# Second graph layer of a fused graph and experts kernel: centred weights, reordered engines, POOL paused for normalised rows

## The chip, the cores and the metric

One core of a Trainium2 chip runs the whole program. The metric is device time in microseconds (us), from a launch's start to its end, of this one core. Five engines work side by side, each on its own ordered queue, and wait for each other by semaphores: PE (matrix products and transposes, into PSUM), DVE, ACT and POOL (elementwise work; POOL on SBUF alone), and SP, which here issues DMAs.

## The reference, cut to what matters

x has 512 rows of 128. Four layers follow each other, each added to x, each reading a layer normalisation of x:

```python
x = x + L0_gnn(layernorm(x), h_neigh, adj, ...)      # attention with 8 heads over 512 neighbours
x = x + L0_ffn(layernorm(x), W1, b1, Wg, bg, Wd, bd) # 8 experts, each row takes the best one
x = x + L1_gnn(layernorm(x), adj, Wq, Wk)            # the stage that is changed
x = x + L1_ffn(layernorm(x), Wg, bg, W1, b1, W2, b2) # 8 experts, the best two by softmax

def L0_ffn(xf):                      # the layer whose results feed the changed stage
    H = gelu(xf @ W1 + b1)
    probs = softmax(H @ Wg + bg)
    e = argmax(probs)
    return probs[e] * (H @ Wd[e] + bd[e])

def L1_gnn(f, adj, Wq, Wk):          # f = layernorm(x)
    Qn = f @ Wq.T / max(norm(f @ Wq.T), 1e-4)
    Kn = f @ Wk.T / max(norm(f @ Wk.T), 1e-4)
    att = softmax(where(adj > 0, Kn @ Qn.T, -9e15))
    prop = att @ f                   # rows without a neighbour: prop = f
    return 0.5 * prop + 0.5 * f
```

Queries and keys are divided by their lengths, so a factor on a row of f cancels there (up to the bound 1e-4): only the centring of the rows matters to them, not their scaling.

## The kernel before

The 512 rows lie in four tiles (t = 0 to 3) of 128. All fp32 products of the expert layers are made of three products of rounded parts, high and low (three_terms, line 1365); splitting the second layer's weights into these parts is POOL's long work (split(c), line 419: 24 chunks, a pair of subtractions for each, for the first 13 also the rounding; ACT rounds the others, high_part, line 600).

Nothing plans the order: each engine's program is written out by hand, one block for each engine (SP line 344, POOL 401, ACT 521, DVE 777, PE 1163). An instruction that waits holds up all that stands behind it on its engine. A PSUM bank is used in turn by several steps, and some waits only guard such a reuse.

*First layers, up to the hidden layer.* PE's loop over eight head pair steps (line 1352) weaves further steps in, by the table woven (line 1345): at (6, 0) attended_back(0), which transposes the attention's rows, at (6, 2) project_out(0). ACT's exponentials (line 554) pace this loop. DVE then adds the residual (first_rows, line 871), takes the statistics of two tiles (statistics and variances, lines 792 and 798), POOL raises the variance to the power -1/2 (power, line 412, ln2a for tiles 0 and 1, ln2b for 2 and 3), DVE scales the rows (first_rows_normed, line 883) and PE transposes them (rows_back, line 1307). POOL does power ln2a, a small weight, chunks 8 to 15, power ln2b, the four diagonal matrices diag (line 502), chunks 16 to 20, power f0, chunks 21 to 23, power f1 and the rest.

*Experts of the first expert layer.* For a tile, PE sums bias and products for 4 experts in one PSUM bank and for the other 4 in a second (experts_tile, line 1391; experts_by_part, line 1410, for tiles 0 and 2). The logits of two tiles (logits, 1469) are copied by ACT (logits_copy, 587), transposed (logits_back, 1481); DVE adds high part, low part and bias and finds the maximum (first_logits, 950), its number (top_numbers, 937) and the gates (first_gates, 959), with an exp on ACT between (logits_function, 591). combine(t, half) (line 977) then adds gate times expert to x2, four experts in a chain of four instructions.

*Second graph layer.* For each tile DVE takes the statistics and writes the centred rows (rows_centred, 1001) and, when POOL's power is there, the scaled rows f_sb (rows_normed, 1007). PE transposes the centred rows (features_back, 1442), ACT copies them (features_copy, 671), PE multiplies with the weights of keys and queries, side by side in wkq (keys_queries, 1450: keys and queries with the rows on partitions, and the queries once more transposed), ACT takes the sums of squares (lengths, 675), DVE applies the bound (bound, 990), POOL takes the power -1/2 (norms, 432), ACT scales the keys (keys_normed, 684), PE transposes them (keys_back, 1461) and ACT copies (keys_copy, 689). attention(j, bank, cols) (line 1488) multiplies, with the mask added by a product with the identity; ACT takes the exponential (attend, 694); own_features and propagate (1496, 1500) sum att @ f with a column of twos for the denominator. keep_warm(count, bank) (line 1168) issues matmuls of zeros that nobody reads.

PE's order around the change (lines 1511 to 1519):

```python
experts_by_part(2, 1, [(2, logits, 1), (3, features_back, 0), (3, logits_back, 1)])
experts_tile(3, [(0, keys_queries, 0), (2, features_back, 1), (4, keys_queries, 1), (4, keys_back, 0),
                 (7, features_back, 2)])
keys_back(1)
keys_queries(2)
keep_warm(6, 2)
keys_back(2)
```

The tuples name a step that is issued behind that piece of the experts' products. The key tiles 0 to 2 are attended first (old), tile 3 later (new); tiles 0 and 1 close their sums together, then 2 and 3 together. DVE adds 0.5 f + x2 and the sums, takes statistics, and the scaled rows go through PE, ACT (high part) and DVE (low part, line 1064) into hidden(0) (line 1568), the first expert's hidden layer, by halves of two tiles.

*Second expert layer.* PE runs hidden(e) and expert_out(e); DVE splits the hidden values and weighs the outputs (split_hidden 1067, weigh 1109), POOL adds them up (add_part, 438). Behind the last split DVE adds the last expert's bias row to tiles 2 and 3 (rows_added, lines 1135 and 1136) and then weighs expert 6.

Of the kernel before, what the change touches and what calls it, by code (L numbers as in the profile page):

```python
# [10 lines left out]
ALU = mybir.AluOpType  # L11
# [28 lines left out]
def _place(table, sizes):  # L40
    at = 0
    for name, size in sizes:
# [8 lines left out]
N_LATE = _place(LATE, [("wo", D), ("w1", HID), ("wg0", KT * E), ("wkq", 2 * D), ("wg1", E), ("b2T", E), ("sel", E * P)])  # L51
ROWS = {}
N_ROWS = _place(ROWS, [("bv", 2 * P), ("bo", D), ("bg0", E), ("bg1", E), ("iota", E), ("b2", D)])
# [12 lines left out]
          ("ln4a", 2), ("ln4b", 2)]  # L66
# [24 lines left out]
TILE_BANK = [4, 0, 2, 0]  # L91

def build(nc, x, adj, early, late, rows, ones, bd, chunks, out):
# [16 lines left out]
    with ExitStack() as ctx:  # L112
# [95 lines left out]
        diag = xbo  # L208
        proj_hi = h_hi[:, 0:2, :]
# [44 lines left out]
        def tok(t):  # L254
# [10 lines left out]
            xc_made lone_made diag_made f_tr f_copied kq_mm q_copied kq_ss kq_max kq_root kq_normed kq_tr  # L265
            kq_copied at2_mm exp2 pv2 x3_made xT4_tr xT4_hi xT4_lo y_half h_mm h_act h_hi_s h_hi_a
            h_lo_s y_mm acc_tr lg1_mm lg1_d lg1_tanh gate1 w_tr w_st wb_mm wb_made
            part_made acc_made fin_tr out_made power_in power_out split w1_high w1_made chain_v pool_chain
            zeroed zeroed_k zeroed_w wg_hi wg_made wg1_hi wg1_made bd_hi bd_made ld_bd lg1_copied lg1_tr
            fs_made lg0_copied lg0_tr warmed stat_made w_hi_a xbo_made""".split()  # L270
# [8 lines left out]
        old, new = slice(0, (T - 1) * P), slice((T - 1) * P, N)  # L279
# [122 lines left out]
        def _(pool):  # L402
# [8 lines left out]

            def power(name):
# [6 lines left out]
            def split(c):  # L419

                hi, lo, raw = weights(c)
                if c < EARLY_CHUNKS:
                    wait_chunk(pool, c)
                    nc.gpsimd.tensor_scalar(hi, raw, 1.0, 0.0, ALU.mult, ALU.add).then_inc(S["pool_chain"], 1)  # L424
                    pool.wait_ge(S["pool_chain"], c + 1)
                else:
                    pool.wait_ge(S["w_hi_a"], c - EARLY_CHUNKS + 1)
# [41 lines left out]
            for n in range(T):  # L469
                nc.gpsimd.tensor_tensor(v_sb[:, n, :], v_sb[:, n, :], r_("bv"), ALU.add).then_inc(S["v_biased"], 1)  # L470
            for c in range(WD_CHUNKS):
# [3 lines left out]
            nc.gpsimd.tensor_scalar(w1_hi, l_("w1"), 1.0, 0.0, ALU.mult, ALU.add).then_inc(S["w1_high"], 1)  # L475
            pool.wait_ge(S["w1_high"], 1)
# [10 lines left out]
            nc.gpsimd.tensor_scalar(wg_st[:, :, 0:E], wg, 1.0, 0.0, ALU.mult, ALU.add).then_inc(S["wg_hi"], 1)  # L487
            pool.wait_ge(S["wg_hi"], 1)
# [3 lines left out]
            nc.gpsimd.tensor_scalar(wg1_st[:, 0:E], l_("wg1"), 1.0, 0.0, ALU.mult, ALU.add).then_inc(S["wg1_hi"], 1)  # L492
            pool.wait_ge(S["wg1_hi"], 1)
# [1256 lines left out]
```

## Time and profile before

| what | us |
|---|---|
| timed runs, device time | 164.58, 165.45, 165.68 (median 165.45) |
| profiled execution, device time | 164.19 |
| its span, first to last instruction | 162.3 |
| busy in the span: PE, DVE, ACT, POOL | 148.6, 115.5, 94.5, 85.9 |
| mean granted clock of PE | 0.996 of full speed |

The profile is of one execution; its numbers are us from the span's start unless marked ns. An instruction has an engine, a line of the kernel (L1166 is the helper mm through which nearly all matmuls go), an operation and its tiles, out<-in. A bracket behind it says how long its engine stood idle before it and what ended that. Some tiles share their memory, and the profile uses the first name: diag shows as xbo, the second layer's probabilities as big.

### The profile page before, as it was taken

How to read it: one execution, taken by the hardware profiler on the slowest of the kernel's cores; microseconds unless marked ns; L12 is line 12 of the kernel's file. 1: busy time of each engine (PE TensorE's matmuls, PEld its weight loads, DVE VectorE, ACT ScalarE, POOL GpSimd, SP SyncE). 2: the span in 40 equal slices, each digit the busy share in tenths (PEclk: the TensorE clock that was granted, in tenths of full speed). 3: DMA queues.
4: the chain of work that ended last, by engine and by line, in shares of the span. 5: the costliest groups of instructions: out<-in, count | busy, mean ns of one | idle time of the engine just before them, and what ended most of it. 6: DMA issues, size and time to landing. Idle time of an engine off the chain costs nothing.

```text
span 162.3 us, 2610 instructions
## 1 busy us (share of the span) xinstructions
PE 148.6 (92%) x841; PEld 108.5 (67%) x842; DVE 115.5 (71%) x334; ACT 94.5 (58%) x183; POOL 85.9 (53%) x121
## 2 busy tenths in 40 slices
PE   7797999999999999989988688989999999999971
PEld 2255666465876688767756356948788888888871
DVE  3778798775852435899939801573998799998994
ACT  3376758456799943491154354616894967876800
POOL 8879999689989999995813202110000033113020
PEclk9999999999999999999999999999999999999998
DMA  5985758992006780000000000000000000000002
GB/s 174 358 255 152 171 168 297 309 320 100 2 0 188 244 274 11 0 0 4 2 0 0 0 0 0 4 0 0 0 0 0 6 2 0 0 0 0 0 4 65
DMA packets 6925, 12.61 MB, mean 78 GB/s; under 512 B 1088, under 2 KB 1984, under 8 KB 6848
## 3 DMA queue, kind: packets, MB, share of 16 engines
q1 hardware_dynamic: 6208, 11.83, 23.9%
q0 software_dynamic: 288, 0.30, 0.8%
q10 hardware_dynamic: 416, 0.33, 0.7%
q8 instruction: 7, 0.11, 0.3%
q14 instruction: 6, 0.05, 0.1%
HBM read 10.22 MB, written 0.26 MB: 65 GB/s over the span
## 4 chain that ended last, share of the span: by engine, by line
PE 73%; DVE 12%; ACT 5%; DMA 3%; issue 2%; POOL 2%; ACTq 0%; DVEq 0%; POOLq 0%
PE ps L1166 68%; DVE x L981 3%; DMA q_st<-h_lo 2%; DVE x L1129 2%; DMA x_sb<-in_x 2%; DVE ps L844 2%; ACT part L582 1%; POOL root L416 1%; PE ps L1232 1%; DVE stats L794 1%; DVE xn L812 1%; ACT L598 1%; ACT big L561 1%; ACT maskT L544 1%; PE ps L1290 1%
## 5 line engine op out<-in xcount | busy, mean ns | idle before, releaser
L445 POOL TENSOR_TENSOR o_sb<-o_sb,part 128x512 f32<-128x512 f32 x5 | 6.9, 1382 | 40.8 <-DVE part L1115 34.8
L844 DVE CUSTOM_DVE_ANT_0 ps<-ps,mask 128x512 f32<-128x512 f32 x32 | 22.0, 704 | 6.5 <-PE ps L1166 6.3
L748 ACT ACTIVATE big<-ps,early_sb 128x512 f32<-128x512 f32 x32 | 20.8, 684 | 8.6 <-PE ps L1166 8.5
L561 ACT ACTIVATE big<-ps 128x1024 f32<-128x1024 f32 x16 | 16.4, 1027 | 6.8 <-PE ps L1166 6.5
L1166 PE MATMUL ps<-q_st,k_st 128*128 128x256 f32 x64 | 18.4, 374 | 0.0
L1166 PE MATMUL ps<-maskT,identb 128*128 128x512 bf16 (+2 forms) x38 | 14.1, 372 | 1.4 <-DMA q_st<-h_lo 0.5
L1166 PE MATMUL ps<-k_st,q_st 96*128 96x512 f32 x32 | 14.2, 459 | 0.9 <-DVE mx L844 0.7
L1078 DVE TENSOR_TENSOR h_lo<-big,h_hi 128x512 fp32r<-128x512 f32 x16 | 12.6, 811 | 1.1 <-ACT h_hi L756 0.8
L1166 PE MATMUL ps<-w_hi,h_hi 128*128 128x512 f32 x32 | 13.2, 412 | 0.0
L1166 PEld LDWEIGHTS ps<-q_st,k_st 128*128 128x128 f32 x64 | 12.5, 195 | 0.9
L1078 DVE TENSOR_TENSOR w_hi<-big,w_hi 128x512 fp32r<-128x512 f32 x16 | 12.4, 811 | 0.5 <-ACT w_hi L756 0.3
L1166 PE MATMUL ps<-w_lo,h_hi 128*128 128x512 f32 x32 | 12.5, 392 | 0.0
L981 DVE SCALAR_TENSOR_TENSOR x<-ps,gate,x 128x128 f32<-128x128 f32 x32 | 11.2, 350 | 0.9
L416 POOL TENSOR_TENSOR root<-base,minus_half 128x2 f32<-128x2 f32 (+2 forms) x9 | 6.2, 689 | 9.7 <-DVE base L805 9.7
L1166 PE MATMUL ps<-w_hi,h_lo 128*128 128x512 f32 x32 | 11.2, 396 | 0.0
L435 POOL TENSOR_TENSOR rs<-rs,minus_half 128x2 f32<-128x2 f32 x4 | 3.3, 826 | 14.0 <-DVE rs L997 14.0
L428 POOL TENSOR_TENSOR w_lo<-w_raw,w_hi 128x256 fp32r<-128x256 f32 x12 | 9.1, 760 | 1.0
L429 POOL TENSOR_TENSOR w_lo<-w_raw,w_hi 128x256 fp32r<-128x256 f32 x12 | 9.0, 748 | 0.0
L1166 PEld LDWEIGHTS ps<-k_st,q_st 96*128 96x128 f32 x32 | 5.9, 188 | 4.2 <-issue 1.5
L1166 PEld LDWEIGHTS ps<-maskT,identb 128*128 128x128 bf16 x39 | 3.8, 97 | 7.2 <-issue 2.6
L1166 PE MATMUL ps<-big,v_sb 128*32 128x256 f32 x128 | 8.6, 385 | 0.0
L424 POOL TENSOR_SCALAR w_hi<-w_raw 128x512 fp32r<-128x512 f32 x12 | 7.6, 637 | 1.5 <-DMA w_raw<-in_chunks 1.5
(253 smaller groups left out, 402.2 us busy)
## 6 DMA issues: line engine op xcount, KB each, us to landing
w_raw<-in_chunks SPq DMA_DIRECT2D x12, 256.0 KB, 6.8
adj_sb<-in_adj SPq DMA_DIRECT2D x4, 256.0 KB, 4.1
k_raw<-in_chunks SPq DMA_DIRECT2D x4, 256.0 KB, 3.2
big<-in_chunks SPq DMA_DIRECT2D x4, 256.0 KB, 4.0
late_sb<-in_late SPq DMA_DIRECT2D x1, 984.0 KB, 8.0
sel<-late_sb SPq DMA_DIRECT2D x1, 512.0 KB, 9.8
q_raw<-in_chunks SPq DMA_DIRECT2D x2, 256.0 KB, 4.4
early_sb<-in_early SPq DMA_DIRECT2D x1, 387.0 KB, 3.3
```

The lines of the kernel that those rows point to most:

```text
L416: nc.gpsimd.tensor_tensor(root[:, a:b], base[:, a:b], minus_half[:, 0:b - a], ALU.pow)\
L424: nc.gpsimd.tensor_scalar(hi, raw, 1.0, 0.0, ALU.mult, ALU.add).then_inc(S["pool_chain"], 1)
L428: nc.gpsimd.tensor_tensor(lo[:, half_cols(0)], raw[:, half_cols(0)], hi[:, half_cols(0)], ALU.subtract)
L429: nc.gpsimd.tensor_tensor(lo[:, half_cols(1)], raw[:, half_cols(1)], hi[:, half_cols(1)], ALU.subtract)\
L435: nc.gpsimd.tensor_tensor(rs[:, t, :], rs[:, t, :], minus_half[:, 0:2], ALU.pow)\
L445: nc.gpsimd.tensor_tensor(acc[:, :], acc[:, :], part[:, e % 2, :], ALU.add).then_inc(S["acc_made"], 1)
L561: nc.scalar.activation(big[:, 2 * h:2 * h + 2, :], ps[:, b:b + 2, :], ACT.Exp, scale=DH ** -0.5)\
L748: nc.scalar.activation(whole[:, c, :], ps[:, (c + 1) % 4, :], ACT.Gelu, bias=e_("fb1", i, E * KT)).then_inc(S["h_act"], 1)
L844: nc.vector.tensor_tensor_reduce(out=ps[:, n % 2, :], in0=ps[:, n % 2, :], in1=mask[:, t, :], scale=1.0, scalar=-3e38, op0=ALU.add, op1=AL ...
L981: ins = nc.vector.scalar_tensor_tensor(out=x2[:, t, :], in0=ps[:, TILE_BANK[t] + half, (e % EH) * D:(e % EH + 1) * D], scalar=gate[:, t, e ...
L1078: nc.vector.tensor_tensor(low[:, c, :], whole[:, c, :], high[:, c, :], ALU.subtract)\
L1166: return nc.tensor.matmul(out_, lhsT, rhs, start=start, stop=stop, skip_group_check=True)
```

## The change

What it does, part by part:

- *Centred weights.* POOL makes identity - 1/128 (centre), PE multiplies it with wkq at (6, 0) ahead of attended_back(0), ACT copies the product over wkq. features_back then transposes x2 itself and waits for combine alone.
- *POOL.* It pauses behind power ln2a and ln2b until DVE has written the normalised rows. It takes over the scaled rows f_sb (rows_normed) and the sum 0.5 f + x2 (kept), a tile at a time, each behind that tile's power; the rest of its order moves around them.
- *First expert layer's gates.* The logits' bias goes in by ACT's copy; PE adds high and low parts by a product with sum8 in place of the transposes; DVE reads the sums from PSUM.
- *ACT.* The table of exp is loaded by a dummy exp behind the last rounding of chunks; logits_copy(1) goes behind features_copy(0) and lengths(0).
- *DVE.* It takes tile 2's and 3's statistics behind combine(3, 1). The last rows of tiles 0 and 1, of 2 and of 3 are finished in three groups.
- *PE.* Steps of the graph layer move forward into the experts' products; the last four experts of tile 3 are made two and two (last_experts), the second pair in bank 3; keys and queries alternate between two banks; attention is cut into ten pieces (ATTEND); keep_warm(6, 2) goes, keep_warm(9, 3) becomes keep_warm(4, 2) and keep_warm(3, 2); the transposes of the last rows and hidden(0) interleave.
- *Tail.* The bias rows of the last expert are added behind the second layer's gates, ahead of the loop over experts 2 to 7.

```diff
@@ POOL @@
             power("ln2a")
+            pool.wait_ge(S["ln2"], 2)
...
             for c in range(WD_CHUNKS, 16):
                 split(c)
             power("ln2b")
+            pool.wait_ge(S["ln2"], 4)
...
+            def rows_normed(t):
+                name = f"f{t}"
+                a = POWER[name][0]
+                pool.wait_ge(S["power_out"], POWER_NO[name] + 1)
+                nc.gpsimd.tensor_scalar(f_sb[:, t, 0:D], x2[:, t, :], mv[:, t, 0:1], root[:, a:a + 1],
+                                        ALU.subtract, ALU.mult).then_inc(S["fr"], 1)
+            def kept(t):
+                pool.wait_ge(S["fr"], t + 1)
+                if t == 0:
+                    pool.wait_ge(S["wkq_mm"], 1)
+                then(nc.gpsimd.tensor_scalar(xf[:, t, :], f_sb[:, t, 0:D], 0.5, 0.0, ALU.mult, ALU.add))
+                nc.gpsimd.tensor_tensor(xf[:, t, :], xf[:, t, :], x2[:, t, :], ALU.add).then_inc(S["fs_made"], 1)
             for c in range(16, 21):
                 split(c)
             power("f0")
-            for c in range(21, N_CHUNKS):
-                split(c)
+            rows_normed(0)
+            kept(0)
+            split(21)
+            split(22)
             power("f1")
+            rows_normed(1)
+            kept(1)
             norms(0)
+            split(23)
             norms(1)
             power("f2")
+            rows_normed(2)
+            kept(2)
             norms(2)
             power("f3")
+            rows_normed(3)
             norms(3)
+            kept(3)
@@ ACT @@
             high_part(23)
-            logits_copy(1)
+            act.wait_ge(S["h0_act"], 2 * KT)
+            act.wait_ge(S["warmed"], 2)
+            nc.scalar.activation(warm[:, :], warm[:, :], ACT.Exp).then_inc(S["warmed"], 1)
...
             features_copy(0)
             lengths(0)
+            logits_copy(1)
+            features_copy(1)
             logits_function(1)
-            features_copy(1)
             keys_normed(0)
             lengths(1)
             keys_copy(0)
             keys_normed(1)
+            keys_copy(1)
             features_copy(2)
-            keys_copy(1)
             lengths(2)
             keys_normed(2)
+            attend(0)
+            attend(1)
+            features_copy(3)
             keys_copy(2)
...
@@ DVE @@
-            rows_centred(0)
+            rows_statistics(0)
             combine(1, 0)
-            rows_normed(0)
             combine(1, 1)
-            rows_centred(1)
+            rows_statistics(1)
             first_logits(1)
-            top_numbers(range(2, 4))
+            first_tops(1)
+            bound(0)
             first_gates(1)
-            bound(0)
             combine(2, 0)
-            rows_normed(1)
+            bound(1)
             combine(2, 1)
-            bound(1)
-            rows_centred(2)
             combine(3, 0)
-            rows_normed(2)
             combine(3, 1)
+            rows_statistics(2)
             bound(2)
-            rows_centred(3)
-            scaled(x2, f_sb, [T - 1], f"f{T - 1}", S["fr"])
-            bound(T - 1)
-            dve.wait_ge(S["fr"], T)
-            nc.vector.scalar_tensor_tensor(out=xf[:, :, :], in0=f_sb[:, :, 0:D], scalar=0.5, in1=x2[:, :, :],
-                                           op0=ALU.mult, op1=ALU.add).then_inc(S["fs_made"], 1)
+            rows_statistics(3)
+            bound(3)
...
+            last_rows(0, [0, 1], 0, "ln4a")
+            last_rows(1, [2], 1, "ln4b")
             scaled(x3, xn, [0, 1], "ln4a", S["ln4"])
+            last_rows(2, [3], 6, "ln4c")
...
             weights_split()
+            dve.wait_ge(S["gate1"], 1)
+            for t in (2, 3):
+                last = rows_added(t, last_weight(t), r_("b2"))
+            then(last)
             for e in range(2, E):
...
-            rows_added(2, last_weight(2), r_("b2"))
-            then(rows_added(3, last_weight(3), r_("b2")))
             weigh(E - 2)
@@ PE @@
+            def centre_weights():
+                pe.wait_ge(S["ld_late"], 16)
+                pe.wait_ge(S["centre_made"], 1)
+                pe.wait_ge(S["o_normed"], 2)
+                mm(ps[:, 7, 2 * P:4 * P], centre, l_("wkq")).then_inc(S["wkq_mm"], 1)
...
-            experts_by_part(2, 1, [(2, logits, 1), (3, features_back, 0), (3, logits_back, 1)])
-            experts_tile(3, [(0, keys_queries, 0), (2, features_back, 1), (4, keys_queries, 1), (4, keys_back, 0),
-                             (7, features_back, 2)])
-            keys_back(1)
-            keys_queries(2)
+            experts_by_part(2, 1, [(1, features_back, 0), (2, keys_queries, 0), (2, logits, 1), (3, features_back, 1),
+                                   (3, logits_back, 1)])
+            experts_tile(3, [(0, keys_queries, 1), (2, keys_back, 0)])
+            last_experts(0, [(1, keys_back, 1), (2, features_back, 2)])
+            last_experts(1, [(1, keys_queries, 2)])
-            keep_warm(6, 2)
+            pe.wait_ge(S["combined"], 6)
+            pe.wait_ge(S["kq_copied"], 2)
+            attention(0)
+            attention(1)
+            features_back(3)
             keys_back(2)
-            pe.wait_ge(S["kq_copied"], last_tile)
-            attention(0, 2, old)
-            features_back(last_tile)
-            attention(1, 3, old)
-            keys_queries(last_tile)
-            attention(2, 4, old)
+            keys_queries(3)
+            pe.wait_ge(S["kq_copied"], 3)
+            attention(2)
...
```

## Rows read from the trace of the kernel before

**Rows 1.** The page, part 4: the chain that ended last, by engine, share of the span
```profile
PE 73%; DVE 12%; ACT 5%; DMA 3%; issue 2%; POOL 2%; ACTq 0%; DVEq 0%; POOLq 0%
```

**Rows 2.** Table by stage: us, busy us of PE, PEld, DVE, ACT, POOL; clock
```profile
80.00:100.00 20.00, 15.93 (x79) 11.42 (x80) 10.95 (x47) 9.37 (x36) 4.87 (x8) 1.00 0.00 0
...
125.00:150.00 25.00, 25.00 (x109) 20.25 (x109) 22.78 (x35) 19.23 (x32) 5.62 (x4) 1.00 0.00 1
```

**Rows 3.** Chain of waits, 81 to 94 us: start, us, what
```profile
82.16 1.28 ACT L598
...
91.73 0.36 DVE x L981
...
92.35 0.77 POOL rs L435
```

**Rows 4.** PE's timeline, 66 to 112 us: start, us, instruction, [idle before]
```profile
72.03 0.72 PE L1166 MATMUL ps<-bd_st,sel 128*128 128x512 f32 x2 [0.58 <-ACT part L582]
...
85.91 0.67 PE L1166 MATMUL ps<-late_sb,xT 128*128 128x256 f32 x2 [1.48 <-issue]
...
88.59 0.39 PE L1166 MATMUL ps<-w_hi,h_lo 128*128 128x512 f32 x1
...
93.57 0.33 PE L1467 MATMUL ps<-early_sb,big 128*128 128x128 f32 x1 [1.76 <-ACT big L686]
```

**Rows 5.** Timelines of DVE, POOL and PE, 122 to 162 us
```profile
126.64 0.75 DVE L1115 SCALAR_TENSOR_TENSOR o_sb<-ps,late_sb,w_raw 128x512 f32<-128x512 f32 x1 [1.48 <-ACT w_raw L760]
...
153.73 1.65 DVE L1129 SCALAR_TENSOR_TENSOR x<-rows_sb,gate,x 128x128 f32<-128x128 f32 x2
...
153.94 1.29 POOL L445 TENSOR_TENSOR o_sb<-o_sb,part 128x512 f32<-128x512 f32 x1 [6.08 <-DVE w_hi L1078]
...
156.22 1.14 PE L1166 MATMUL ps<-w_v,w_hi 128*128 128x256 f32 x8 [0.91 <-DVE part L1115]
```

**Rows 6.** PE's timeline around the keys and queries of tile 0
```profile
80.51 0.59 PE L1166 MATMUL ps<-late_sb,xT 128*128 128x256 f32 x2
...
81.08 0.47 PE L1166 MATMUL ps<-w_hi,h_hi 128*128 128x512 f32 x1
```

**Rows 7.** ACT's timeline in the first attention, 44 to 48 us
```profile
45.35 1.04 ACT L561 ACTIVATE big<-ps 128x1024 f32<-128x1024 f32 x1
```

**Rows 8.** POOL's groups, shapes apart: line, instruction, count; busy us, mean ns; idle before
```profile
L416 POOL TENSOR_TENSOR root<-base,minus_half 128x1 f32<-128x1 f32 x4 | 2.2, 560 | 1.6 <-DVE base L805 1.6
...
L502 POOL TENSOR_TENSOR xbo<-early_sb,lone 128x128 f32<-128x128 f32 x4 | 1.5, 410 | 0.0
...
L450 POOL TENSOR_SCALAR identb<-early_sb 128x128 bf16<-128x128 f32 x1 | 0.3, 287 | 0.0
```

**Rows 9.** DVE's timeline, 44 to 126 us
```profile
48.64 0.61 DVE L812 TENSOR_SCALAR xn<-x,mv,root 128x128 f32<-128x128 f32 x2 [0.77 <-POOL root L416]
...
65.19 0.77 DVE L812 TENSOR_SCALAR xn<-x,mv,root 128x128 f32<-128x128 f32 x2 [1.31 <-POOL root L416]
...
75.43 1.50 DVE L981 SCALAR_TENSOR_TENSOR x<-ps,gate,x 128x128 f32<-128x128 f32 x4
...
92.19 0.29 DVE L794 BATCH_NORM_STATS2 stats<-x 128x6 f32<-128x128 f32 x1
...
92.73 0.15 DVE L805 TENSOR_SCALAR base<-mv 128x1 f32<-128x1 f32 x1
```

**Rows 10.** POOL's timeline, 44 to 75 us
```profile
48.60 0.19 POOL L492 TENSOR_SCALAR wg_st<-late_sb 128x8 fp32r<-128x8 f32 x1
...
64.46 0.70 POOL L416 TENSOR_TENSOR root<-base,minus_half 128x2 f32<-128x2 f32 x1
```

**Rows 11.** PE's timeline where the hidden layer of expert 0 has ended
```profile
111.48 0.39 PE L1166 MATMUL ps<-xT_hi,wg_st 128*16 128x512 f32 x1
```

**Rows 12.** The warm-up matmuls (ns least/median/most); the clock's table behind the last matmul
```profile
L1166 PE MATMUL ps<-idle x10: 379/622/634, 1.0 to 4.3; 128*128 128x512 bf16 x10
...
159.00:161.50 2.50, 0.00 (x0) 0.00 (x0) 0.93 (x3) 0.00 (x0) 0.00 (x0) 0.88 0.35 105
```

More of the change, by code:

```diff
@@ L588, in logits_copy @@
                 act.wait_ge(S["lg0_mm"], hf + 1)
-                nc.scalar.copy(lgT[:, half_cols(hf)], ps[0:2 * E, LG_BANKS[hf], front]).then_inc(S["lg0_copied"], 1)
+                nc.scalar.activation(lgT[:, half_cols(hf)], ps[0:2 * E, LG_BANKS[hf], front], ACT.Identity,
+                                     bias=l_("bg0")[0:2 * E, :]).then_inc(S["lg0_copied"], 1)
             def logits_function(hf):
@@ L778, in _ @@
         def _(dve):
-            steps = {"n": 0, "stats": 0}
+            steps = {"n": 0, "stats": 0, "tops": 0}
             def then(ins):
@@ L1012, in _ @@
             first_rows_normed(1)
-            top_numbers(range(0, 2))
+            first_tops(0)
             first_rows_low(1)
@@ L1121, in _ @@
             weights_split()
-            for e in range(2, E):
-                split_hidden(e, [0, 1])
-                weigh(e - 2)
-                split_hidden(e, [2, 3])
             last_e = E - 1
@@ L1133, in last_weight @@
                 return gate[:, t, last_e:E]
-            rows_added(2, last_weight(2), r_("b2"))
-            then(rows_added(3, last_weight(3), r_("b2")))
+            dve.wait_ge(S["gate1"], 1)
+            for t in (2, 3):
+                last = rows_added(t, last_weight(t), r_("b2"))
+            then(last)
+            for e in range(2, E):
+                split_hidden(e, [0, 1])
+                weigh(e - 2)
+                split_hidden(e, [2, 3])
             weigh(E - 2)
@@ L1398, in experts_tile @@
                         pe.wait_ge(S["combined"], 2 * (t - 2) + half + 1)
+                    if t == T - 1 and half:
+                        break
                     expert_bias(t, half)
@@ L1535, in _ @@
                 for t in (0, 1):
-                    propagate(t, j)
+                    last = propagate(t, j)
+            last.then_inc(S["pv2"], 1)
             pe.wait_ge(S["kq_copied"], T)
-            attention(last_tile, 7, slice(0, N))
-            for j in range(last_tile):
-                attention(j, 2 + j, new)
-            pe.wait_ge(S["exp2"], T)
-            for t in (0, 1):
-                last = propagate(t, last_tile)
+            for i in range(6, len(ATTEND)):
+                attention(i)
@@ L1622, in second_broadcast @@
                 broadcast_weights(1)
-            hidden(0)
+            for c in (1, 2, 3, 0):
+                hidden_by_half(0, c)
+                if c == 1:
+                    last_rows_back(2)
+            last_rows_back(3)
+            for c in range(KT):
+                hidden_by_half(1, c)
             pe.wait_ge(S["wg1_made"], 1)
```

322 lines of the change are left out of this document (198 added, 124 removed).

## The prediction, made before the changed kernel was run

> **What bounds the kernel now.** I read the chain of waits first, then a table by stage, then each engine's timeline where PE stands still. The chain is 73% PE [rows 1]. From 112 us to 154 us PE hardly pauses (25.00 of 25.00 us in the row shown), so what the stages before it win or lose passes straight through; in the graph stage, 80 to 100 us, PE works only 15.93 of 20 us [rows 2]. That stage is the one the change rewrites. There the chain leaves PE: ACT loads a table for 1.28 us ahead of exp(logits), DVE adds the experts of tiles 2 and 3 in steps of 0.36 us up to 92.09, then POOL's power, ACT and PE follow in a row [rows 3]. PE stands still for 1.48 us ahead of the keys of tile 1 and for 1.76 us ahead of keys_back(2) [rows 4]. At the end DVE is last: two additions of a bias row take 1.65 us while POOL adds too, and PE waits 0.91 us for what follows them [rows 5].
>
> **1. Weights centred on PE.** One more fp32 matmul with 256 moving columns, on PE ahead of attended_back(0), and one ACT copy behind attended_copy(0). keys_queries takes 0.57 us from its start to the next matmul's, for 256 + 128 columns of the same kind [rows 6]; two thirds of that is about 0.4. PE runs there between waits for ACT's exponentials, 1.04 us each [rows 7]; the copy makes these some 0.4 us late, and PE's own short waits swallow part. Bounds 0 and 0.8 (both in full); I take **0.26**. POOL's centring operation (0.29 us by its nearest row, L450 [rows 8]) falls into POOL's wait for chunks ahead of 32 us and costs nothing; without that cover, its 0.29.
>
> **2. POOL's pauses.** Behind power ln2a POOL now waits for DVE's two normalised rows, which end at 48.64 + 0.61 = 49.25 [rows 9]; before, it went on at 48.60 [rows 10]. That is 0.70 us with the semaphore. Queued behind the pause are chunks 8 to 15, which fill POOL without a hole up to power ln2b at 64.46 [rows 10]; DVE's next rows wait for that power (1.31 us idle [rows 9]), and PE, in order, for the rows. So the pause is on the path: +0.70. The second pause keeps POOL off those rows: I take 0.61 for them, as at 48.64, instead of 0.77: -0.16. With part 1, everything restarts **0.79 us later** at 66 us. Bounds: 0 (if PE had slack there) to 1.3.
>
> **3. From tile 2 to the last expert.** DVE loses what moved to POOL or fell away, but the larger thing is the order: the table load goes into ACT's idle time at 74 to 75.5, the logits' copy behind the first keys, and only 256 columns of experts end last. Four experts take 1.50 us while POOL splits chunks [rows 9], no more than four single steps in the chain, so POOL's new work doesn't slow them. DVE has its logits at 80.7 (their transposes come behind the first keys and features_back(1) on PE); 0.47 for maximum and difference, 0.2 for exp without a load, the numbers of the tops and the bound, 0.7 for the gates: it combines from 82.5 on and has all but two experts by 88.1.
>
> Now PE sets the end. It starts tile 2 at 72.03 + 0.79 = 72.82. Its old work runs from 72.03 to 84.27 (the hole's start, 85.91 - 1.48, less 0.16 of drain) and from 85.91 to 88.82 [rows 4]: 12.24 + 2.91. features_back(2), keys_back(1) and keys_queries(2) come into it: 0.2 + 0.2 + 0.57. That gives 72.82 + 16.12 = 88.94, and with drain and two experts (0.15 + 0.75) the rows of tile 3 at **89.85, 2.2 us earlier** than 92.09.
>
> That PE meets no hole up to there is tight: keys_back(0) is due at 83.97, its norm leaves POOL at 83.15 and ACT at 83.55. Six small POOL operations stand ahead of it now. For one with a single input I take 0.35 (0.29 for 128 columns), for kept's pair 0.80 with its wait (0.29 + 0.41) [rows 8]; from below 0.2 each, from above the 0.77 of a norm [rows 3].
>
> **4. The gain meets POOL's queue.** Behind 89.85: tile 2's statistics on DVE, 0.69 (92.19 to 92.88 [rows 9]); on POOL power f2 0.56 [rows 8], rows_normed(2) 0.35, kept(2) 0.80, norms(2) 0.75 with the waits between; kq_root comes at about 93.15 against 93.12 before, because rows_normed and kept stand ahead of norms and the statistics now follow the last expert. All 2.2 us are gone. What stays is order: with ACT's 0.37 keys_back(2) runs at 93.65 (93.57 before [rows 4]), but two attention pieces and features_back(3) are already done, so keys_queries(3) follows at 94.6, the first two tiles' sums close at 100.45 and tile 3's at 103.8. Tile 3 then costs its chain alone: reciprocal to variance 1.25, xT_lo of the first half 0.4, scaling 0.6, transposes with ACT and DVE 1.6, the second half of hidden(0) 1.4, some 1.4 for the queues between: 110.5 against 111.48 [rows 11]. **-1.0** at full clock; with the bounds above -1.8 to +0.2.
>
> **5. The hole and the clock.** keep_warm(6, 2) is gone, and PE has nothing between features_back(3), done at 90.25, and keys_back(2) at 93.65; keys_queries(3) then waits for ACT to 94.6. So 4.3 us with 0.2 us of work in them. Before, a hole of 1.76 us with six warm-up matmuls ahead left the granted clock at 1.00. Behind the last matmul of the kernel PE is idle; the row from 159.0 to 161.5 has a mean of 0.88, so the clock went to 0.50 (1.2 GHz) for 0.6 of its 2.5 us, near 160.9 [rows 12]: 2 us after the work ended. The new hole is longer. The way back: of the ten warm-up matmuls at the start the median takes 622 ns, the fastest 379 [rows 12], and their starts spread over 3.3 us where nine gaps of 0.23 would be 2.1; the surplus of 1.2 us, at 0.23 a gap, makes 5 slow gaps or some 2.5 us of work at the low level. I take 2.9 us at half speed from 94.6 on: PE's work is late by **1.45**; bounds 0 (the clock holds) and 2.2.
>
> The Trainium skill, page "TensorE: Matmul & The Clock Gate", section "Why this matters for your kernels", asks for no long idle gaps between bursts of matmuls, because an idle TensorE goes back to half rate. By that page alone the sum has the 1.45 in it; by the row of the 1.76 us hole alone it has not.
>
> **6. The tail.** The two additions (1.65 us beside POOL's add) leave the place behind 153.73 for 123.4, ahead of a DVE wait of 1.48 us that covers their 0.65 [rows 5]; without that cover they cost it. weigh(6) then starts at 153.93 with its 0.75 (one operand in PSUM, as in the combining that POOL doesn't slow), and PE's 0.91 us of waiting go. Next is DVE's addition into acc, which waits for POOL's (done at 155.23) and starts 0.95 earlier than before. **-0.92**; if POOL blocked weigh(6) too, -0.27.
>
> The table load of part 3 is 1.28 us in the chain, exp right behind it [rows 3]. The Trainium skill, "ScalarE: Activation LUTs", section "What ACT_TABLE_LOAD costs", counts 2.66 us for a switch, a drain included; here no drain shows. By the page moving the load would be worth up to 1.4 more; the row decides, and PE sets that stage's end anyway.
>
> **Sum.** -1.0 - 0.92 + 1.45 = -0.47 (the 0.79 is inside the -1.0). The profiled execution took 164.19 us (span 162.3), so 163.7 in its own terms. The three timed runs go from 164.58 to 165.68, median 165.45; I subtract from the middle of all four, 164.95: **164.5 us**, own range 163.4 to 165.8. About 1%, 1.65 us, can be told from no change.
>
> **Rivals.**
> - *The clock holds* (0.30). For it: 1.76 us did no harm, and keys_back(2) lies in the hole. Against: 4.3 us. 164.95 - 1.92 = 163.0.
> - *POOL's queue becomes the bound: slower* (0.15). If the small POOL operations cost 0.77 like a norm, the six ahead of norms(0) take 2.3 us more, of which keys_back(0) has 0.4 of slack: PE, in order, stands in the middle of tile 3 for 1.9. Then rows_normed(2) and kept(2) add 1.1: -0.47 + 3.0 = +2.5, 167.5. It decides from 0.07 us more for each. Against: 0.29 and 0.41 for the same columns [rows 8].
> - *The tail gives little* (0.10): POOL's add blocks weigh(6), the move wins 0.27: 165.15.
>
> **Chances.** Forecast 0.45. Faster by over 1% (below 163.8): four fifths of the first rival, a quarter of the forecast, a little of the last: 0.36. Slower (above 167.1): most of the POOL case and the long end of the clock: 0.13. Same: 0.51. Range 162.6 to 166.6: the clock held with cheap POOL operations at one end, the clock lost for longer or half of POOL's price at the other.
>
> **What would show it.** Right: DVE's rows ahead of rows_back(1) end near 66.75; exp(logits) without a load in front of it near 81.3; the last combination near 89.9; on PE a hole of 3 us or more ahead of keys_back(2), with the granted clock at 0.50 for 2 to 4 us from about 93; bias additions at 123 and no 0.91 us wait in the tail. Wrong: a clock of 1.00 throughout (then 163.0); rows_normed or one of kept's over 0.45 on POOL with PE waiting at keys_back(0) or (1); POOL at power ln2b by 64.5 as before.

## The result, and the profile after

The changed kernel takes 167.41 us (median of 4 runs, 167.06 to 168.03) beside 165.38 for the kernel before (4 runs, 164.58 to 165.68): ratio 1.014, interval 1.009 to 1.020. It is slower by 1.4%, where 164.5 was forecast. Its profiled execution took 168.03 us, span 166.2. In what follows a median is of all runs of a kernel, while a ratio leaves out the runs that took over 1.5% longer than the fastest of the same kernel: two of e4's twelve (170.6 and 172.3 us), one each of e9's and e12's, and 11 of the 81 of the kernel before beside them.

Where the chain that ended last runs, by engine, after (page, part 4), to be held against [rows 1]:

```profile
PE 62%; POOL 13%; DVE 12%; ACT 6%; issue 3%; DMA 2%; POOLq 1%; DVEq 0%; ACTq 0%
```

PE's share has gone from 73% to 62%, POOL's from 2% to 13%. The table by stage (us; busy us of PE, PEld, DVE, ACT, POOL; granted clock) answers to [rows 2]:

```profile
80.00:100.00 20.00, 14.30 (x76) 11.24 (x75) 9.55 (x42) 5.54 (x27) 11.45 (x19) 0.92 0.00 0
...
98.00:100.00 2.00, 2.00 (x7) 1.46 (x7) 0.01 (x1) 0.74 (x5) 0.00 (x0) 0.50 0.00 0
...
125.00:150.00 25.00, 25.00 (x112) 20.30 (x111) 23.80 (x39) 18.51 (x32) 4.22 (x3) 1.00 0.00 1
```

From 125 to 150 us PE is still busy throughout. In the graph stage PE works 14.30 of 20 us instead of 15.93, and POOL 11.45 instead of 4.87; from 98 to 100 us the clock stands at 0.50, the lower of its two levels (1.2 GHz), where before's had 1.00. Narrower rows of the same table put it there for 6.8 us, from 96.8 to 103.7 us.

The chain of waits from 73 to 97 us (start, us, what) shows the half of POOL's 13% that matters, 11.3 us. Nearly all the rest lies ahead of 20 us, where the chain now runs over POOL instead of DMA and DVE; no time was lost there, since at 44 us the two kernels still keep step (see part 1 below).

```profile
73.56 3.00 DVE h_lo L953 x4
...
77.26 0.56 POOL root L439
...
77.92 0.81 POOL f_sb L531
...
78.81 0.31 POOL xf L539
...
79.19 0.46 POOL xf L540
79.65 0.70 POOL w_big L450
...
82.43 0.54 POOL root L439
...
83.06 0.85 POOL f_sb L531
...
84.83 0.70 POOL rs L457
...
85.56 0.37 ACT big L741
...
87.01 0.71 POOL rs L457
...
93.17 0.56 POOL root L439
...
93.84 0.81 POOL f_sb L531
...
95.56 0.69 POOL rs L457
```

This is to be read as one queue. From the root of tile 0 at 77.26 to the norm (rs) at 84.83 each piece is POOL's and waits only for the one before: root, rows_normed (f_sb), kept (xf, twice), two weight splits, and the same again for tile 1. The first thing that ACT may use, rs of tile 0, is the last in that row. Then ACT's keys and the lengths behind them, DVE's bound (rs L1070), POOL's second norm and ACT follow one by one. From 93.17 the pattern comes back for tile 2: root 0.56, f_sb 0.81, xf 0.31 and 0.45, and only then rs. In [rows 3] nothing of POOL's stands ahead of its rs at 92.35: the rs follows DVE's last addition and the bound, and the tile's root was done at 89.35, 3 us before.

What PE and DVE make of it (start, us, instruction, idle time and its releaser), for [rows 4, 5] and [rows 9]:

```profile
72.81 0.72 PE L1241 MATMUL ps<-bd_st,sel 128*128 128x512 f32 x2 [0.58 <-ACT part L630]
...
85.98 0.33 PE L1573 MATMUL ps<-early_sb,big 128*128 128x128 f32 x1 [0.90 <-ACT big L741]
...
88.17 0.33 PE L1573 MATMUL ps<-early_sb,big 128*128 128x128 f32 x1 [0.35 <-ACT big L741]
...
96.69 0.37 PE L1573 MATMUL ps<-early_sb,big 128*128 128x128 f32 x1 [3.94 <-ACT big L741]
97.57 1.22 PE L1241 MATMUL ps<-late_sb,xT 128*128 128x256 f32 x2 [0.51 <-ACT xT L727]
...
160.10 1.04 PE L1241 MATMUL ps<-w_v,w_hi 128*128 128x256 f32 x8
```

```profile
66.15 0.61 DVE L872 TENSOR_SCALAR xn<-x,mv,root 128x128 f32<-128x128 f32 x2 [2.40 <-POOL root L439]
...
86.58 0.35 DVE L1070 SCALAR_TENSOR_TENSOR rs<-base,ss 128x2 f32<-128x2 f32 x1 [1.81 <-ACT squares L734]
...
91.62 0.74 DVE L1046 SCALAR_TENSOR_TENSOR x<-ps,gate,x 128x128 f32<-128x128 f32 x2 [0.95 <-PE ps L1241]
...
128.36 0.61 DVE L1198 SCALAR_TENSOR_TENSOR x<-rows_sb,gate,x 128x128 f32<-128x128 f32 x2
```

PE starts tile 2 at 72.81 (forecast 72.82), then waits 0.90 and 0.35 us at keys_back(0) and keys_back(1) and 3.94 us at keys_back(2). DVE waits 1.81 us for ACT's lengths of tile 1 in the middle of its experts; the rows of tile 3 are done at 92.36 (91.62 + 0.74), the forecast was 89.85 and before 92.09. At the end of the kernel the bias rows run at 128.36 without a wait, and PE goes on at 160.10 without the 0.91 us of [rows 5].

### The profile page after: what moved, and what is told of

It reads as the page before. It is cut to its first block, busy times and chain, and to the rows that moved or that the text cites. A ratio compares the mean times of both kernels' runs of the same rounds, so it can differ in the third digit from the quotient of the medians.

```text
span 166.2 us, 2688 instructions
## 1 busy us (share of the span) xinstructions
PE 151.0 (91%) x862; PEld 112.4 (68%) x862; DVE 113.0 (68%) x323; ACT 95.7 (58%) x188; POOL 92.7 (56%) x135
## 4 chain that ended last, share of the span: by engine, by line
PE 62%; POOL 13%; DVE 12%; ACT 6%; issue 3%; DMA 2%; POOLq 1%; DVEq 0%; ACTq 0%
PE ps L1241 58%; POOL k_st L327 3%; POOL mask L476 2%; DVE x L1046 2%; DVE h_lo L953 2%; POOL root L439 2%; DMA x_sb<-in_x 2%; POOL f_sb L531 1%; POOL rs L457 1%; DVE stats L853 1%; ACT big L807 1%; PE ps L1307 1%; DVE xn L872 1%; POOL w_big L450 1%; POOL w_big L451 1%
## 5 line engine op out<-in xcount | busy, mean ns | idle before, releaser
L609 ACT ACTIVATE big<-ps 128x1024 f32<-128x1024 f32 x16 | 16.4, 1026 | 6.7 <-PE ps L1241 6.3
L1241 PE MATMUL ps<-maskT,identb 128*128 128x512 bf16 (+3 forms) x42 | 15.5, 370 | 1.0 <-ACT q_st L600 0.8
L439 POOL TENSOR_TENSOR root<-base,minus_half 128x1 f32<-128x1 f32 (+2 forms) x10 | 6.6, 664 | 16.5 <-DVE base L865 16.4
L1241 PE MATMUL ps<-w_hi,h_hi 128*128 128x512 f32 (+1 forms) x36 | 14.1, 392 | 0.0
L1241 PE MATMUL ps<-w_lo,h_hi 128*128 128x512 f32 (+1 forms) x36 | 13.2, 368 | 0.0
L1241 PE MATMUL ps<-w_hi,h_lo 128*128 128x512 f32 (+1 forms) x36 | 12.0, 374 | 0.2 <-DVE h_lo L953 0.2
L1241 PEld LDWEIGHTS ps<-maskT,identb 128*128 128x128 bf16 x42 | 4.3, 102 | 6.3 <-issue 2.9
L476 POOL TENSOR_SCALAR mask<-adj_sb 128x512 bf16<-128x512 int32 x4 | 7.7, 1929 | 0.3
```

The lines of the kernel that those rows point to most:

```text
L439: nc.gpsimd.tensor_tensor(root[:, a:b], base[:, a:b], minus_half[:, 0:b - a], ALU.pow)\
L476: nc.gpsimd.tensor_scalar(mask[:, t, :], adj_sb[:, t, :], 0.0, MASKED, ALU.is_equal, ALU.mult)\
L609: nc.scalar.activation(big[:, 2 * h:2 * h + 2, :], ps[:, b:b + 2, :], ACT.Exp, scale=DH ** -0.5)\
L1241: return nc.tensor.matmul(out_, lhsT, rhs, start=start, stop=stop, skip_group_check=True)
```

## The experiments

Every time below is a median beside runs of before on the same chip; "ratio" is to those. The theory after reading the profile: norms(t) stands behind rows_normed(t) and kept(t) in POOL's queue and everything waits for it. Its rival: TensorE's (PE's) clock, lost in the hole of 3.94 us, makes most of the difference.

**Idle matmuls in the hole** (e1)

```diff
             features_back(3)
+            keep_warm(15, 1)
             keys_back(2)
```

> The changed kernel with 15 idle matmuls (about 3.5 us at 0.23 us each) in TensorE's hole between features_back(3) and keys_back(2). The clock theory (the 3.9 us hole lets TensorE's clock fall to half for 6.8 us and that is most of the loss): the granted clock stays full through 94 to 102 us, matmuls of 97 to 102 us take half as long, and the time falls by 1.0 to 2.0 us, to 165.4 to 166.4. The POOL theory (norms(2) stands behind rows_normed(2) and kept(2), and everything waits for it): the clock is only a companion; keys_back(2) stays at about 96.7 us and the time falls by less than 0.7 us, to 166.7 to 167.4.

Measured: 164.98 us, ratio 1.002 (0.998 to 1.005), against 1.014 without. PE's timeline of this run:

```profile
92.17 3.40 PE L1241 MATMUL ps<-idle 128*128 128x512 bf16 x15
96.26 0.33 PE L1573 MATMUL ps<-early_sb,big 128*128 128x128 f32 x1 [0.70 <-ACT big L741]
97.14 0.70 PE L1241 MATMUL ps<-late_sb,xT 128*128 128x256 f32 x2 [0.55 <-ACT xT L727]
```

keys_back(2) still runs at 96.26, so the queue is untouched, but the first two matmuls of keys_queries(3) take 0.70 us, in the changed kernel 1.22. The mean clock is 0.995 or more in all 12 runs, while none of the changed kernel's four had over 0.990. So the clock is a cost of its own, 2.0 us by the ratios (2.4 by the medians themselves), and more than the POOL theory allowed it. What is left at full clock has to be compared with before at full clock, and there the runs of before fall into two groups by the mean clock that is listed with each: of the 23 beside e1, 12 have 0.995 or more and take 163.8 to 164.8, eleven have 0.985 to 0.989 and take 165.7 to 167.0. Against the first, with a middle near 164.1, the change without its clock costs 0.9 us.

**Norms first** (e2; the last split, too, goes behind norms(1))

```diff
             power("f0")
-            rows_normed(0)
-            kept(0)
             split(21)
             split(22)
             power("f1")
-            rows_normed(1)
-            kept(1)
             norms(0)
-            split(23)
+            rows_normed(0)
+            rows_normed(1)
             norms(1)
+            split(23)
             power("f2")
-            rows_normed(2)
-            kept(2)
             norms(2)
+            rows_normed(2)
             power("f3")
-            rows_normed(3)
             norms(3)
-            kept(3)
+            rows_normed(3)
+            for t in range(T):
+                kept(t)
```

> The changed kernel with POOL's order alone changed: norms(t) ahead of rows_normed(t), all four kept(t) at the end. The POOL theory: norms(0) comes at about 83.0 instead of 84.8 us, norms(2) at about 93.8 instead of 95.5, keys_back(2) at about 95.0 instead of 96.7, and the time falls by 1.5 to 2.0 us, to 165.4 to 165.9. The clock theory: the hole is still 2.3 us and more, the clock still falls, and the time falls by less than 0.8, to 166.6 or above.

Measured: 162.09 us, ratio 0.982 (0.976 to 0.989): 3.2% from 1.014, some 5 us, far more than either theory said, and faster than before. POOL's timeline:

```profile
82.25 0.70 POOL L457 TENSOR_TENSOR rs<-rs,minus_half 128x2 f32<-128x2 f32 x1 [1.03 <-DVE rs L1068]
82.94 1.60 POOL L531 TENSOR_SCALAR f_sb<-x,mv,root 128x128 f32<-128x128 f32 x2
...
91.03 0.55 POOL L439 TENSOR_TENSOR root<-base,minus_half 128x1 f32<-128x1 f32 x1 [4.32 <-DVE base L863]
91.55 0.70 POOL L457 TENSOR_TENSOR rs<-rs,minus_half 128x2 f32<-128x2 f32 x1
```

The norm of tile 0 starts at 82.25 (84.79 after), and that of tile 2 at 91.55, right behind its root, against 95.52. Of these 4 us the three operations taken from ahead of it explain 1.8; the rest is that the root itself comes 2.1 us earlier, because PE no longer stops in tile 3 and DVE no longer at the bound of tile 1:

```profile
92.70 0.33 PE L1571 MATMUL ps<-early_sb,big 128*128 128x128 f32 x1 [2.10 <-ACT big L739]
```

PE has no wait at keys_back(0) or keys_back(1) any more, and its hole ahead of keys_back(2) is 2.10 us.

**The two places apart** (e8)

```diff
             power("f2")
+            norms(2)
             rows_normed(2)
             kept(2)
-            norms(2)
```

> The changed kernel with one exchange in POOL's queue: norms(2) ahead of rows_normed(2) and kept(2); the order at tiles 0 and 1 stays. It splits the 5 us of e2_norms_first: keys_back(2) comes 1.7 us earlier than in the changed kernel (at 94.6 to 95.0 us). If the place at tile 2 is the greater part, 163.5 to 164.5; if the greater part comes from tiles 0 and 1 (TensorE's two waits at keys_back(0) and keys_back(1) and what follows from them), 165.0 to 166.0.

Measured: 164.19 us, ratio 0.994 (0.990 to 0.998).

```profile
85.70 0.33 PE L1573 MATMUL ps<-early_sb,big 128*128 128x128 f32 x1 [1.02 <-ACT big L741]
...
94.58 0.33 PE L1573 MATMUL ps<-early_sb,big 128*128 128x128 f32 x1 [2.10 <-ACT big L741]
```

keys_back(2) comes at 94.58, 1.7 us ahead of e1's 96.26, and the wait at keys_back(0) is still there. At full clock the five such runs here take 162.9 to 163.4, e1 has 164.98 and e5, below, 161.23: the queue's order costs about 1.9 us at tile 2 and as much again at tiles 0 and 1.

**Norms first and idle matmuls** (e5): e2's order, and keep_warm(8, 1) at the place of e1's.

> POOL's order as in e2_norms_first, and 8 idle matmuls (1.8 us) in the 2.1 us hole that this leaves ahead of keys_back(2). If POOL's order and the clock are two separate costs, the clock stays full and the time falls by 0.8 to 1.6 below e2_norms_first, to 160.5 to 161.3 beside a before of 164.8. If the half clock of e2_norms_first lay beside waits on ScalarE and VectorE, it stays at 161.6 to 162.4.

Measured: 161.23 us, ratio 0.977 (0.973 to 0.981); six runs from 161.1 to 161.9, all with a clock of 0.997 or more.

```profile
91.04 1.89 PE L1239 MATMUL ps<-idle 128*128 128x512 bf16 x8
93.30 0.33 PE L1571 MATMUL ps<-early_sb,big 128*128 128x128 f32 x1 [0.37 <-ACT big L739]
```

The hole is down to 0.37 us. Of e2's six runs three had kept the clock (161.1 to 161.8) and three had lost it (162.4 to 162.9), so the median gains 0.9: queue and clock are two costs that add up.

**Without the pauses** (e4)

```diff
             power("ln2a")
-            pool.wait_ge(S["ln2"], 2)
...
             power("ln2b")
-            pool.wait_ge(S["ln2"], 4)
```

> The changed kernel without POOL's two waits on the normalised rows (ln2 at 2 and 4). By the prediction's step 2 the second pause costs 0.7 to 0.8 us at 66 us, and all that follows comes earlier by that: 166.6 to 166.8. If the delay is taken up by a later wait, or if POOL's work beside VectorE's normalisation slows it by as much as the pause costs, the time stays at 167.2 to 167.6.

Measured: 166.00 us, ratio 1.007 (1.002 to 1.012). By the ratios that is 1.2 us faster than the changed kernel, more than the 0.7 expected, and most of it comes another way. DVE's timeline:

```profile
65.47 0.78 DVE L870 TENSOR_SCALAR xn<-x,mv,root 128x128 f32<-128x128 f32 x2 [1.70 <-POOL root L439]
...
73.53 1.61 DVE L951 TENSOR_TENSOR h_lo<-part,h_hi 128x256 fp32r<-128x256 f32 x4
75.07 0.28 DVE L851 BATCH_NORM_STATS2 stats<-x 128x6 f32<-128x128 f32 x1
```

The normalised rows at 65.47 take 0.78 us beside POOL instead of 0.61, as the prediction took it, and PE starts tile 2 at 72.52, only 0.3 us earlier than after. The gain lies behind that: the four h_lo of the hidden layer take 1.61 us where they take 3.00 after, and tile 0's statistics start at 75.07 instead of 76.49. In the changed kernel POOL, held up by 1.4 us in the two pauses, still runs weight splits (two SBUF inputs, like h_lo) beside them. In the kernel before, where POOL's last such split ends at 73.75, the four take 2.16 us:

```profile
72.55 2.16 DVE L893 TENSOR_TENSOR h_lo<-part,h_hi 128x256 fp32r<-128x256 f32 x4
```

**The splits moved instead** (e12): the pauses stay, two of the five splits ahead of tile 0's root go behind it.

```diff
-            for c in range(16, 21):
+            for c in range(16, 19):
                 split(c)
             power("f0")
...
-            split(21)
-            split(22)
+            split(19)
+            split(20)
             power("f1")
...
             norms(0)
-            split(23)
+            split(21)
             norms(1)
+            split(22)
+            split(23)
```

> The changed kernel, pauses kept, with two of the five weight splits that POOL runs ahead of the root of tile 0 moved behind (19 and 20 between f0 and f1, the rest behind norms(0) and norms(1)). If the pauses cost time because they push POOL's splits beside VectorE's four h_lo, these fall from 2.7 to 3.0 us to 1.6 to 1.8, the statistics of tile 0 come at about 75.0 us, and the time falls like that of e4_no_pause, to 165.4 to 166.4. If the wait itself is the cost (0.7 us at 66 us), nothing changes: 166.8 to 167.5.

Measured: 165.80 us, ratio 1.004 (1.001 to 1.008).

```profile
73.53 1.43 DVE L955 TENSOR_TENSOR h_lo<-part,h_hi 128x256 fp32r<-128x256 f32 x4
```

With the pauses in place and nothing on POOL, h_lo takes 1.43 us. So the pause itself is cheap; what it pushes POOL's splits into is not. The 3.00 us of the changed kernel are not four slow subtractions but one; its timeline from 73.6 to 75.4 us has, among others:

```profile
73.13 0.76 POOL L451 TENSOR_TENSOR w_big<-big,w_big 128x256 fp32r<-128x256 f32 x1
...
73.56 2.00 DVE L953 TENSOR_TENSOR h_lo<-part,h_hi 128x256 fp32r<-128x256 f32 x1
...
73.83 0.76 POOL L450 TENSOR_TENSOR w_big<-big,w_big 128x256 fp32r<-128x256 f32 x1
...
74.53 0.76 POOL L451 TENSOR_TENSOR w_big<-big,w_big 128x256 fp32r<-128x256 f32 x1
```

The first h_lo ends 0.28 us behind the last of POOL's splits (75.56 and 75.29); the other three take 0.41 each. The Trainium skill, "SBUF — State Buffer", section "SBUF: two separate sides", says that VectorE (DVE) with two inputs in SBUF and a GpSimd (POOL) operation that reads SBUF exclude each other for a whole instruction. The trace agrees: h_lo gets nothing done beside a split, here for three splits in a row, and the experts' combination, with one input in PSUM, keeps its 0.35 us beside them.

**ScalarE's (ACT's) order** (e3)

```diff
-            keys_normed(0)
             lengths(1)
+            keys_normed(0)
             keys_copy(0)
```

> The changed kernel with one exchange on ScalarE: lengths(1) ahead of keys_normed(0). If the wait of bound(1) (1.81 us on VectorE, ahead of the second half of tile 2) is on the path, combined 8 comes up to 1 us earlier than 92.4 us and the time falls by 0.5 to 1.0, to 166.4 to 166.9. If TensorE's last experts end last there anyway (VectorE waits 0.95 us for them), it stays within 0.3 of 167.4.

Measured: 166.81 us, ratio 1.012 (1.006 to 1.018), which can't be told from 1.014. DVE's 1.81 us wait is covered: it is gone in e3, and DVE waits for PE's last experts instead (0.65, 0.67 and 1.46 us).

**The price of rows_normed** (e7 and e9)

```diff
-                nc.gpsimd.tensor_scalar(f_sb[:, t, 0:D], x2[:, t, :], mv[:, t, 0:1], root[:, a:a + 1],
-                                        ALU.subtract, ALU.mult).then_inc(S["fr"], 1)
+                nc.gpsimd.tensor_scalar(f_sb[:, t, 0:D], x2[:, t, :], 0.25, 0.5,
+                                        ALU.subtract, ALU.mult).then_inc(S["fr"], 1)
```

> The changed kernel with rows_normed computed from two constants instead of each row's mean and root (the normalisation of the kept rows and of the attended values is left out); POOL's order is untouched. If the price of rows_normed (0.80 to 0.84 us where the prediction took 0.35) is what failed, each falls to about 0.30, norms(0) comes 1.0 us and norms(2) 0.5 us earlier, PE waits less, and the time is near the prediction, 164.3 to 165.3 beside a before of 164.8. If the place of norms(2) in the queue decides whatever the price, it stays above 165.8.

e9 keeps the scalars of each row and has ALU.mult, ALU.add in place of ALU.subtract, ALU.mult.

> The changed kernel with rows_normed as multiply and add (x times root plus mean) in place of subtract and multiply; so the rows are not normalised rightly, and the pair of scalars per row stays. It measures what makes the 0.80 us. If the first operation decides (subtract 0.65 to 0.66 us with constants, multiply 0.30), each falls to 0.30 to 0.50; norms(0) comes 0.6 to 1.0 and norms(2) 0.3 to 0.5 us earlier than in the changed kernel, and the time, at the price that the prediction assumed, is 165.0 to 166.0 beside a before of 164.8. If the pointers decide, it stays at 0.75 to 0.85 and at 166.2 to 167.2.

Measured: e7 166.11 us, ratio 1.006 (1.002 to 1.009); e9 166.17, ratio 1.007 (1.002 to 1.011). POOL's groups, shapes apart (line, instruction, count; busy us, mean ns; idle before), first the changed kernel, then e7, then e9:

```profile
L531 POOL TENSOR_SCALAR f_sb<-x,mv,root 128x128 f32<-128x128 f32 x4 | 3.2, 812 | 0.4
...
L539 POOL TENSOR_SCALAR xf<-f_sb 128x128 f32<-128x128 f32 x4 | 1.2, 301 | 0.2
...
L493 POOL TENSOR_SCALAR xf<-early_sb 128x128 f32<-128x128 f32 x1 | 0.7, 657 | 0.0
```

```profile
L531 POOL TENSOR_SCALAR f_sb<-x 128x128 f32<-128x128 f32 x4 | 2.6, 650 | 0.3
```

```profile
L531 POOL TENSOR_SCALAR f_sb<-x,mv,root 128x128 f32<-128x128 f32 x4 | 1.8, 448 | 0.4
```

One shape, 128x128, one input, and four prices: 0.30 for multiply and add with constants (L539), 0.45 with a pair of scalars per row (e9), 0.65 to 0.66 for subtract first with constants (e7, and the centring matrix, L493), 0.81 for subtract first with scalars per row. A subtraction as the first operation costs 0.35 more, the scalars 0.15; e7's expected 0.30 was wrong, for constants alone leave 0.65. In either run 1.3 to 1.4 of e2's 5 us come back, with 0.45 close to the price that the prediction took (by keys_back(2), at 95.78 and 95.53 instead of 96.69, it is 0.9 and 1.2; no run of the two is at full clock). As long as norms(t) stands at the end of the row, the price of what stands ahead of it is the smaller part.

**The tail alone** (e6): the kernel before with its two bias rows right behind the gates, as in the change's last part.

```diff
             weights_split()
+            dve.wait_ge(S["gate1"], 1)
+            for t in (2, 3):
+                last = rows_added(t, last_weight(t), r_("b2"))
+            then(last)
             for e in range(2, E):
...
-            rows_added(2, last_weight(2), r_("b2"))
-            then(rows_added(3, last_weight(3), r_("b2")))
```

> The kernel before with the sixth part of the change alone: the two bias rows of tiles 2 and 3 right behind the gates instead of at the end. The prediction's step 6: the wait of 0.91 us ahead of the last tile's transposed rows goes, 163.7 to 164.1 beside a before of 164.8. The rival: VectorE's 1.3 us there push the later splits and TensorE waits for them: 164.6 to 165.2.

Measured: 164.20 us, ratio 0.995 (0.991 to 1.000). DVE's bias rows and PE's last rows:

```profile
124.55 0.62 DVE L1125 SCALAR_TENSOR_TENSOR x<-rows_sb,gate,x 128x128 f32<-128x128 f32 x2
...
156.28 1.04 PE L1168 MATMUL ps<-w_v,w_hi 128*128 128x256 f32 x8
```

The bias rows take 0.62 us for both instead of 1.65, and PE's wait is gone. From the end of hidden(0) to the end of the span the profiled runs need 50.8 us before, 49.7 here and 49.8 in the changed kernel. The medians differ by 0.88, and so do the runs at full clock: five of these 12, 163.0 to 163.7, beside 163.8 to 164.9. In the profiled run the clock was lost in a hole that is before's own; the table by stage shows it (clock in the third column from the end):

```profile
96.00:98.00 2.00, 2.00 (x6) 1.46 (x6) 0.00 (x0) 0.63 (x2) 0.00 (x0) 0.50 0.00 0
```

**The clock of the kernel before** (e11): its keep_warm(6, 2) raised to keep_warm(13, 2).

> The kernel before with 13 instead of 6 idle matmuls in its hole ahead of keys_back(2). If what separates its runs near 164.1 from those near 165.7 is the clock alone, all runs show the full clock and the median is 163.8 to 164.4. If the hole is not where the clock falls, a third to a half of the runs stay near 165.7.

Measured: 164.16 us, ratio 0.996 (0.993 to 1.000). All 12 runs have 0.995 or more. So the hole of [rows 4], 1.76 us behind six idle matmuls, is one from which the clock falls in some executions: 40 of the 81 runs of before that stand beside these experiments have a mean clock of 0.990 or less.

**Norms first, idle matmuls, no pauses** (e10)

> POOL's order with norms first, 8 idle matmuls in the hole, and POOL's two pauses taken out. If the pauses cost what they cost in e4_no_pause (VectorE's four h_lo at 1.6 instead of 2.7 to 3.0 us, because POOL's splits are done by then), it is 0.8 to 1.4 below e5_norms_warm: 159.8 to 160.5. If TensorE's own work is the bound there by now, 160.9 to 161.4.

Measured: 161.16 us, ratio 0.975 (0.971 to 0.979), not to be told from e5's 0.977. h_lo takes 1.61 us, as in e4, but PE has no wait from 72.58 us, where it starts tile 2, to its idle matmuls at 90.21: it is the bound there now, and DVE's gain ends as a longer wait for PE (1.30 us ahead of the logits of tiles 2 and 3, in e5 0.62). Both beat the kernel before by 3.9 us, 2.9 of them at full clock.

## Why the prediction was wrong

At full clock the prediction's steps gave -1.9 us (its sum without the 1.45 of part 5). Measured at full clock it is e1 against before: +0.9. The missing 2.8 and the clock make the error. By the changed kernel's profile part 3 is 2.5 short and part 4 another 0.5 (keys_back(2) at 96.69 instead of 93.65; in e1, where h_lo was shorter, at 96.26), and the tail gave 0.1 more.

*Parts 1 and 2, 0.79 us later at 66 us.* The sum was right: the rows ahead of rows_back(1) end at 66.76, tile 2 starts 0.78 later. That is luck, for its two halves are others. Part 1 can be read on ACT, which keeps step with before up to the twelfth exponential (44.04 us, before 44.18):

```profile
45.43 0.38 ACT L686 COPY late_sb<-ps 128x256 f32<-128x256 f32 x1
45.70 1.04 ACT L609 ACTIVATE big<-ps 128x1024 f32<-128x1024 f32 x1
```

The thirteenth follows at 45.70 (45.35 in [rows 7]), so the new copy makes it 0.5 us late instead of 0.26. Without pauses 0.5 is still there at tile 2 (72.52 against 72.03); the pauses had 0.3 instead of 0.54. And the sum stopped too early: it asked who waits for the paused queue's next power, not beside what the delayed splits would then run. That is 1.4 us on DVE at 73.5 to 76.5 against e4, and 0.84 against before (3.00 and 2.16).

*Part 3, the rows of tile 3 at 89.85.* **This is the step that failed**: that PE meets no hole up to the last expert, with rows_normed on POOL at 0.35 us. The rows came at 92.36. Of the 2.5 us PE's waits are 1.5 (0.23 for h_lo at 75.62, 0.90, 0.35). Outside them PE took 17.1 us from tile 2 to the last expert instead of 16.12. In e10, where it doesn't stop there, it takes 16.4: so 0.3 is work that the sum left out (the product with sum8 takes 0.54, the transposes in its place took 0.22), and the remaining 0.7 goes with the three stops (16.7 in e5, which has one), beyond the idle time in their brackets. The warning was in the text: keys_back(0) had 0.4 us of slack and six POOL operations ahead, and "small" was priced by the nearest row with a single input, which was a multiplication. rows_normed subtracts: 0.80 to 0.84 instead of 0.35. Two of them (0.9 more), and tile 0's root 1.1 us later than the forecast had it, mostly for h_lo, are most of what put rs of tile 0 at 85.52 instead of 83.15. Singly, the cheaper rows_normed of e9 and the moved splits of e12 win 1.3 and 1.6 us by the ratios; whether the two add up no run shows. The table load did move, to 74.26, and exp ran without it at 81.98 (81.3 forecast): right, and worth nothing, since POOL and PE were later.

*Part 4, POOL's queue.* Its form was right: the norm follows rows_normed and kept. Its size was short by the same price: from the rows of tile 3 to keys_back(2) it took 3.8 us, measured 4.3, with rows_normed(2) at 0.81. From keys_back(2) to the end of hidden(0) it forecast 16.85 us; at full clock it is 17.0 (e1, e5, e8 and e10), 17.9 before. It took the queue's order as it stood; e8 shows that 1.9 us lay in that order alone.

*Part 5, the clock.* Right in direction, short in size: 3.94 us of hole instead of 3.4, and 6.8 us at the lower level in the profiled run, from 96.8 on, instead of 2.9 (behind the same hole 3.4 in the profiled runs of e3 and e4, whose mean clock is 0.990). The stretch from keys_back(2) to the end of hidden(0) gives the price: 17.0 at full clock, 18.2 to 18.4 with 3.4 us at the lower level (e2, e3, e4, e7), 19.7 with 6.8 in the changed kernel (18.8 and 18.9 in e12 and e9). So 1.2 to 2.7, where 1.45 was taken with bounds 0 and 2.2. The page of the Trainium skill that the prediction weighed there ("TensorE: Matmul & The Clock Gate", section "Why this matters for your kernels") is borne out in its direction; but the holes of 1.76 us (before) and 2.10 us (e2, e8) lost the clock too, in some runs. What the prediction couldn't see in one profile is that before pays this too, in some of its runs.

*Part 6, the tail.* -0.92 forecast; -1.05 in the profile (49.8 against 50.8), and e6 has it by itself.

The rival that came true is the slower one, POOL's queue as the bound, at 167.5 with a chance of 0.15: PE stood in the middle of tile 3 (1.25 us, it said 1.9), and the rows of tile 2 delayed their norm. Its price per operation (0.77) holds for rows_normed and for kept's pair, not for every small one. The range ended at 166.6 and its chance was too low: the argument against it rested on rows with other operations. That 167.5 is so near to 167.41 is partly luck: it had the stops at 1.9 us and the clock at 1.45 (measured 2.0 to 2.4), and nothing for h_lo or for what goes with a stop.

## What to carry to other kernels

When work moves to an idle engine, read that engine's queue as a chain: what the other engines wait for goes first, and what is needed late (kept, here: done from 79 us on, read from 106) goes to the end. Price a moved operation by a row with the same first operation and the same kind of scalars, and ask beside what the queue behind it will now run. A hole left in TensorE can cost twice, once as idle time and once as a lower clock behind it; idle matmuls that end before the next real one cost nothing here (e5 at 161.2 beside e2's runs at full clock, 161.1 to 161.8).

## What was not expected of the hardware

- GpSimd's (POOL's) price depends on the first operation: 0.30 us for multiply and add on 128x128 fp32, 0.65 for subtract and multiply or subtract and add; scalars per row add 0.15.
- VectorE's (DVE's) subtraction of two SBUF operands (128x256) takes 0.41 to 0.43 us alone. Beside GpSimd's splits it either waits for all that are queued, 2.00 us in one, with the splits at their usual 0.76 (the changed kernel, e5), or the two take turns, VectorE at 0.96 and GpSimd at 0.92 (e1). Which of the two comes out differs from run to run and shifts what follows by 0.4 us.
- TensorE's clock can fall for 3.4 us or for 6.8 us behind the same hole of 3.9 us, and behind one of 1.8 to 2.1 us in some executions and not in others.
